# Waits for weights moved to the preceding product's last matmul, with other counts of unused matmuls

## The edit

In both product functions the wait for the weights of the next product stands ahead of the last matmul of the product before it in the stream; the first steps of each stage keep theirs. Thirteen warm-up matmuls after the mixing weights become eight, and the scores visit of head 0 begins with nine matmuls whose results are written over.

```diff
--- before.py
+++ after.py
@@ -541,7 +541,7 @@
             for m in range(C // NB):
                 ins = pe.matmul(bank[0][:, m * B:(m + 1) * B], cw[:, m * P:(m + 1) * P], onehot, start=True, stop=True)
             ins.then_inc(mix_raw, 1)
-            warm_up(13)
+            warm_up(8)
 
             def mix(g):
 
@@ -567,6 +567,8 @@
                     for kt in range(2):
                         for lo, xpart in ((0, xs_hi), (0, xs_lo), (1, xs_hi)):
                             col = wa_cols(j, h) + lo * WA_LO[j] + kt * P
+                            if k == 5:
+                                weights_ahead(s, j)
                             ins = pe.matmul(dst[:, :], wa[:, col:col + P], xpart[:, j - 1, kt, n * CH:(n + 1) * CH],
                                             start=(first and k == 0), stop=(k == 5), skip_group_check=True)
                             k += 1
@@ -576,19 +578,35 @@
                         for kt in range(2):
                             for xpart, lo in ((xs_hi, 0), (xs_hi, 1), (xs_lo, 0)):
                                 col = (WV_LO if lo else WV)[j] + kt * 256
+                                if k == 11:
+                                    weights_ahead(s, j)
                                 ins = pe.matmul(dst[:, tp * 256:(tp + 1) * 256], xpart[:, j - 1, kt, t * P:(t + 1) * P],
                                                 wv[:, col:col + 256], start=(first and k == 0), stop=(k == 11),
                                                 skip_group_check=True)
                                 k += 1
                 ins.then_inc(p_done[j], 1)
 
-            def weights(s, j):
+            def weights_ready(s, j):
 
                 if s < N_QK:
                     if s % 2 == 0 and j != 2 and j != 5:
                         pe.wait_ge(w_lo[j], s // 2 + 1)
                 elif s % 4 == 0:
                     pe.wait_ge(v_lo[j], quad(s) + 1)
+
+            def first_weights(s):
+                return s < 2 or N_QK <= s < N_QK + 4
+
+            def weights(s, j):
+
+                if first_weights(s):
+                    weights_ready(s, j)
+
+            def weights_ahead(s, j):
+
+                s, j = {6: (s, 5), 5: (s + 1, 1), 1: (s - 1, 7), 7: (s + 1, 2), 2: (s - 1, 4), 4: (s, 3), 3: (s + 1, 6)}[j]
+                if s < N_ST and not first_weights(s):
+                    weights_ready(s, j)
 
             def p1(s):
                 weights(s, 1)
@@ -656,6 +674,13 @@
                 pe.wait_ge(c21_done, 2 * h + 2)
                 pe.wait_ge(gq_hi, 2 * h + 2)
                 pe.wait_ge(c22_done, 2 * h + 2)
+                if h == 0:
+
+
+                    for i in range(9):
+                        cols = slice(i * C, (i + 1) * C)
+                        pe.matmul(dst[i % NB * C:(i % NB + 1) * C, 0:C], blk["q_lo", 0][:, cols], blk["k_lo", 0][:, cols],
+                                  start=True, stop=True)
                 for n in range(NCH):
                     s, part = 2 * h + n % 2, ("lo", "hi")[n // 2]
                     q, k = blk["q_" + part, s % (3 if part == "lo" else 2)], blk["k_" + part, s % 2]
```

## What the kernel has to compute

```
h   = einsum('bct,bcd->bdt', x, cond_w[itok])          # x: 64 x 32 x 512
q,k,v = h @ Wq + bq, h @ Wk + bk, h @ Wv + bv          # 512 -> 4096, 32 heads of 128
q,k = rms_norm(q, gq), rms_norm(k, gk)                 # over all 4096
o   = softmax(q k^T / sqrt(128)) v                     # per batch entry (32 tokens) and head
x   = x + o @ Wo + bo
w_eff = codebook-quantized (weight + lora) + lora
x   = x + 2 * experts(x @ w_eff.T)                     # 8 experts of rank 16, softmax router
```

## Where the time went without the edit

| | |
|---|---|
| three runs | 1491.22, 1494.36, 1494.54 us |
| profiled execution, its own time | 1492.13 us |
| its span | 1490.2 us |
| instructions | 37,196 |
| mean granted TensorE clock | 0.998 |
| TensorE matmul busy | 1477.2 us (99%), 15,653 matmuls |
| TensorE weight load busy | 1270.1 us (85%) |
| VectorE, ScalarE, GpSimd busy | 1081.6, 728.1, 747.4 us |
| chain that ended last | TensorE 95%, VectorE 2% |
| L570, q/k products, in the chain | 41% |
| L579, value products | 20% |
| L782, output projection | 24% |
| L666, scores | 3% |
| instruction queues | 124 packets with 2.03 MB, and 43 with 0.35 MB |

### Profiler output for the unedited kernel

One profiled execution on the slowest core, in us unless ns is written; L12 is line 12 of the kernel. 1 busy time (PEld: TensorE's weight loads), 2 busy tenths in 40 slices (PEclk: granted clock), 3 DMA queues, 4 the chain that ended last, 5 costly groups with the idle time before them and its releaser, 6 DMA issues.

```text
span 1490.2 us, 37196 instructions
## 1 busy us (share of the span) xinstructions
PE 1477.2 (99%) x15653; PEld 1270.1 (85%) x15653; DVE 1081.6 (73%) x1495; ACT 728.1 (49%) x1329; POOL 747.4 (50%) x531
## 2 busy tenths in 40 slices
PE   9999999999999999999999999999999999999999
PEld 8778888878788888888999999999888878878877
DVE  7678778677686877874498888898677666667663
ACT  6666676666667667676333333344443222222221
POOL 6468777777677777786344444463443112112100
PEclk9999999999999999999999999999999999999999
DMA  3110111101111111101444344346474244244230
GB/s 147 58 44 30 36 44 44 44 30 37 44 32 40 37 44 44 42 31 39 148 143 135 123 140 135 132 160 212 158 234 127 84 133 128 75 139 129 72 115 29
DMA packets 105911, 134.74 MB, mean 90 GB/s; under 512 B 6016, under 2 KB 88064, under 8 KB 105232
## 3 DMA queue, kind: packets, MB, share of 16 engines
q1 hardware_dynamic: 105280, 132.23, 27.0%
q10 hardware_dynamic: 464, 0.13, 0.0%
HBM read 86.20 MB, written 46.14 MB: 89 GB/s over the span
## 4 chain that ended last, share of the span: by engine, by line
PE 95%; DVE 2%; issue 0%; ACT 0%
PE bank L570 41%; PE bank L782 24%; PE bank L579 20%; PE bank L739 4%; PE bank L666 3%; PE bank L838 1%; PE bank L810 1%; DVE accr L1431 1%; DVE qreg L1430 1%; PE bank L560 0%; PE bank L796 0%; PE bank L822 0%; DVE ep L1373 0%; PE bank L831 0%; DVE sqst L1490 0%
## 5 line engine op out<-in xcount | busy, mean ns | idle before, releaser
L570 PE MATMUL bank<-xs_hi,wa 128*128 128x512 f32 x1792 | 566.5, 394 | 4.7 <-issue 1.3
L1245 POOL TENSOR_TENSOR accr<-accr,sqst 128x512 f32<-128x512 f32 x248 | 348.7, 1416 | 170.7 <-ACT sqst L986 120.8
L570 PEld LDWEIGHTS bank<-xs_hi,wa 128*128 128x128 f32 x1792 | 337.6, 188 | 79.2 <-issue 6.4
L570 PE MATMUL bank<-xs_lo,wa 128*128 128x512 f32 x896 | 350.0, 391 | 0.0
L579 PE MATMUL bank<-wv,xs_hi 128*128 128x256 f32 x1792 | 323.4, 283 | 1.1 <-DVE vo L1477 0.9
L782 PE MATMUL bank<-ot,wo_main 128*128 128x512 f32 x1344 | 319.3, 394 | 0.0
L782 PEld LDWEIGHTS bank<-ot,wo_main 128*128 128x128 f32 x1344 | 249.6, 188 | 55.2 <-issue 2.9
L579 PEld LDWEIGHTS bank<-wv,xs_hi 128*128 128x128 f32 x1792 | 279.6, 192 | 3.4 <-issue 3.0
L579 PE MATMUL bank<-wv,xs_lo 128*128 128x256 f32 x896 | 253.5, 283 | 0.0
L1333 DVE TENSOR_TENSOR wa<-wraw,wa 128x256 fp32r<-128x256 f32 (+1 forms) x160 | 156.4, 979 | 108.9 <-ACT wa L897 107.3
L1080 ACT ACTIVATE ot<-bank,vec 128x256 fp32r<-128x256 f32 x256 | 100.2, 475 | 244.8 <-PE bank L782 147.2
(11 more groups left out here) (191 smaller groups left out, 1726.9 us busy)
## 6 DMA issues: line engine op xcount, KB each, us to landing
sqst<-v_spill SPq DMA_DIRECT2D x62, 512.0 KB, 5.2
wraw<-in_wqk SPq DMA_DIRECT2D x32, 512.0 KB, 3.5
v_spill<-vo SPq DMA_DIRECT2D x64, 256.0 KB, 2.3
v_spill<-sqst SPq DMA_DIRECT2D x64, 256.0 KB, 2.2
score_spill<-sqst SPq DMA_DIRECT2D x32, 256.0 KB, 2.0
wraw<-in_wv SPq DMA_DIRECT2D x16, 512.0 KB, 4.9
wraw<-score_spill SPq DMA_DIRECT2D x16, 512.0 KB, 4.1
accr<-in_wo SPq DMA_DIRECT2D x16, 512.0 KB, 5.8
```

The lines of the kernel that those rows point to most:

```text
L570: ins = pe.matmul(dst[:, :], wa[:, col:col + P], xpart[:, j - 1, kt, n * CH:(n + 1) * CH], start=(first and k == 0), stop=(k == 5), skip_g ...
L1245: pool.tensor_tensor(a, a, sq_slot(count), ALU.add).then_inc(acc_done, 1)
```

## On the chip

The edit hardly moved the run time (-0.45%).

The changed kernel took 1486.53 us (median of six runs, 1483.73 to 1487.6); the kernel before took 1492.83 us (median of six, three of them timed beside it, 1491.22 to 1494.54). The ratio is 0.9955 with a 95% interval of 0.9943 to 0.9968; the medians lie 6.3 us, or 0.4%, apart. A ratio here is worked out from the single runs of both kernels and need not be the quotient of the two medians.

A forecast was written before the change was run, and what follows sets the result against it. TensorE was taken to bound the kernel, with 95% of the span in its chain of waits. From 1494.4 us, 6.7 for the stops and 0.5 for the waits came off: 1487.2 us, range 1481 to 1493.

The forecast's parts named there:

- The waits by themselves: Scores stage, five product boundaries a head: moving the weights' wait from beside another wait gives back 0 to 1 us.
- The stops: Two TensorE stops at scores visits, read as late instruction packets: 2.73 + 1.26 us, plus 2.7 at lower clock, given back.
- Where the new boundaries would fall: Scores visits: with about 426 instructions a head, packet boundaries fall some 57 instructions in, away from the ends, hardly drifting.
- The start: Warm-up and first scores visit: five warm-up matmuls fewer and nine small ones more mainly shift the phase.
- The rival that was named: Scores visits: every third head meets nearly the same phase, ten stops of 4 us, about 1527 us; chance of slower 0.11.

## Looking back

### Why the prediction was right

**The main cause.** The change made the kernel 6.3 us faster (1492.83 to 1486.53 us, ratio 0.9955) because TensorE no longer runs out of instructions in the q/k stage. Its stream comes in packets of 16 KB, 256 instructions. A scores visit, one for each head, is 128 tiny matmuls with their weight loads: 256 instructions in 1.3 us, a whole packet. Before the change two visits, the 13th and the 16th, ended near a packet's end while the transfer of the next packet had begun only 1.1 and 1.7 us after the visit's start. TensorE stood still for 1.3 and 2.9 us, and 13 matmuls after the longer stop ran at half the clock, another 2.7 us. With 204 waits folded into matmuls the stream is 188 instructions shorter in net and a head 426 long instead of 431, and no visit stops. Neither part of the change does this alone: with the waits moved and the unused matmuls left as they were the kernel took 1491.08 us (ratio 0.9973) and had four short stops; with the other counts of unused matmuls alone, 1497.18 us (ratio 1.0015) and five stops.

**That the packet is what was missing** is shown by time and by place. In the kernel before one single DMA packet moved while TensorE stood in the 16th visit (DMA view of 371 to 376 us in 40 slices, then the queue):

```profile
GB/s 0 0 0 0 0 0 0 0 0 0 0 0 0 0 0 0 0 0 131 0 0 0 0 0 0 0 0 0 0 0 0 0 0 0 0 0 0 0 0 0
...
q8 instruction: 1, 0.02, 1.2%
```

It started at 373.3 us, took 0.9, and TensorE went on at 375.67, 1.4 us after it had landed. And in the kernel before and five of its variants, four of them with other counts of instructions, every stop of TensorE marked "issue" that was 0.9 us or longer, eighteen in all, ended at the same place: 193 or 194 by count of TensorE's instructions modulo 256. So did the eleven shorter ones of all traces. The Trainium skill, "Advanced Engine Details and Errata", section "ISA Cache", states a cache of 32 KB, on TensorE 128 KB, with lines of 16 KB for 256 instructions and only two of them. The size of a line agrees with the traces (123 packets of 16,384 bytes for 31,547 instructions); how many are held no run here shows.

**The waits by themselves: forecast 0 to 1 us, measured nothing.** With the waits in both places, so that each is met early but the stream keeps its length, the kernel took 1493.03 us against 1493.35 (ratio 0.9999, 0.9989 to 1.001), and TensorE stood still again, for 2.4 us, after the same 125th matmul of the 16th visit. The times alone leave room for 1.6 us either way; but over fourteen heads without a stop, 70 of the 155 boundaries, the two traces differ by 0.04 us. One pair of matmuls at such a boundary had taken 0.12 us more than its neighbours, and it was right not to multiply that by 155 boundaries: 18 us would have been three times the gain.

**The stops, forecast 6.7 us:** the two traces show 1.3 + 2.9 + 2.7 = 6.9 us. Where the new boundaries would fall rested on two slips that nearly cancelled, which was luck. The longer stop was in the 16th visit, not "the 14th or so", and an unused product of plain fp32 is four instructions of the stream, not two. So the boundaries still came where they were put, some 57 instructions into those visits: 48 to 66.

**The start, forecast as a mere shift of phase, was mis-sized.** Five warm-up products fewer let the mixing begin 3.4 us sooner; ScalarE and VectorE, not ready yet, took back most of it, and about 1.1 us stayed at the first scores visit. The sum had no term for it. With thirteen warm-up products and four unused ones (the same places in the stream) the kernel took 1486.89 us; its trace was 0.9 us behind that of the changed kernel at the first visit and 0.2 at the 31st, so little of that start lasts.

**The value stage, which the sum left out.** The trace of the changed kernel waits 2.9 us for VectorE there, that of before 0.9. That is hardly a price of the change: the kernel with the waits in both places, whose stream is as long as that of before, waited 3.0 us, and so did the one in which the waits stayed and only the counts changed. So the traces account for 8.3 us by the end of the q/k stage and the medians for 6.3; why a typical run of the kernel before lies no further off stays open. Part of the scatter arises at this wait: in six of the eight traces that have it at its full length the granted clock was 0.50 just after it, and from its end to the kernel's end they took 492.5 to 493.8 us. In the changed kernel's trace, that of the kernel with both waits and that of before the clock was 1.00 there and this part took 491.1 to 491.2 us. The single runs fit that: the changed kernel took 1483.73 to 1485.75 us where the mean granted clock was 1.000 and 1487.3 to 1487.6 where it was 0.999.

**The number.** The forecast of 1487.2 us started from 1494.4 us, a median of three, and took off 7.2 us; the medians of six lie 6.3 us apart. That it came so near is in part luck: it held 0.5 us for waits that brought nothing, and left out the earlier start, 1.1 us, and the 2.0 us lost between the two traces in the value stage.

**The rival that was named,** a bad phase that stalls some ten visits, is real and was mis-sized: the counts of unused products decide it. Fifteen more of them (60 instructions) put the end of a packet at the end of every third visit, and eight stopped: 1511.18 us, 18.4 us above the kernel before, where 10 x 4 us less the 7 gained, 33 us, had been forecast. But place alone is not enough, which the prediction did not see. From the second visit on, every stop of over 1 us in the q/k stage was at a visit whose last semaphore, the scaled high part of q from ScalarE, comes 0.2 us ahead of it, as in every third. Where it came 1.9 us ahead, the same place cost about 1 us or less (the changed kernel without its nine unused products, 1489.65 us; the waits moved alone, 1491.08 us). In all traces, where a visit of the first kind stopped, the transfer of the packet had begun 0.9 to 1.7 us after the visit's start; in the other kind, with a packet's end as near, 0.4 to 0.8 us ahead of it. By these times the semaphore delays the packet; no run moved the semaphore by itself, so this is argued and not shown. And the counts without the shorter head made the kernel slower, 1497.18 us (ratio 1.0015), since at 431 instructions a head the boundary drifts across the visits' ends in any case.

### What to carry to other kernels

Where an engine that is always busy shows a wait for "issue" inside a run of tiny instructions, count its instructions modulo 256: a stop that keeps its place there points to a missing packet of instructions, and folding a semaphore wait into a matmul, or a few unused instructions ahead, moves it. A loop of which a few rounds come to nearly a whole number of packets, as three heads of 426 do to five, keeps its phase: the stops then stay away or come again and again. Check the phase after every edit, since four tiny products here decided between four stops and none, and fifteen cost 25 us. A gap seen at one boundary is not the price of all: look at the neighbours of the same kind first.

### What the runs showed of the hardware

- Whether the granted clock falls after a stop does not follow from the stop's length. In the kernel with fifteen more products it fell after five of the eight, one of them only 1.76 us long, and stayed at 1.00 after the third, 2.59 us long, the fifth and the seventh:

```profile
321.00:323.00 2.00, 2.00 (x10) 1.65 (x9) 1.75 (x3) 1.10 (x3) 1.30 (x1) 1.00 0.34 131
...
644.00:646.00 2.00, 2.00 (x6) 1.57 (x5) 0.83 (x2) 0.14 (x1) 0.20 (x1) 0.50 0.24 68
```

- In the eighteen stops of 0.9 us or longer, 1.2 to 1.5 us passed from the end of the last packet's transfer to the first matmul after the stop.
- A matmul of plain fp32 stands in the trace as two matmuls with two weight loads, four instructions of the stream: the six at the kernel's start show as twelve matmuls.
- One semaphore wait on a matmul costs no instruction of its own; a second beside it does: moving 204 such second waits to matmuls without one took the waits that are instructions from 429 to 225.
